# Layer 2's transfer queue: the read of a head's skewed rows placed ahead of the next head's store

### What is the reference?

```python
# L2: B = 8 items, T = 512 tokens, C = 128, H = 16 heads, d = 8
rel = jnp.tril(idx[:, None] - idx[None, :])
rk = embk[rel]                      # the table has 128 places; farther ones use its last
rv = embv[rel]
att = jnp.einsum('bhtd,bhsd->bhts', q, k) * scale + jnp.einsum('bhtd,tsd->bhts', q, rk)
att = jax.nn.softmax(jnp.where(causal[None, None], att, -jnp.inf), axis=-1)
y = jnp.einsum('bhts,bhsd->bhtd', att, v) + jnp.einsum('bhts,tsd->bhtd', att, rv)
```

### Which lines change?

In the loop over the heads `read_rel(k - 1)` is now issued ahead of `send_rel(k)`. No transfer, size, buffer or semaphore changes.

```diff
                 for k in range(2, HN + LEAD + 2):
+                    if k <= HN:
+                        read_rel(k - 1)
                     if k < HN:
                         send_rel(k)
-                    if k <= HN:
-                        read_rel(k - 1)
                     if 0 <= k - LEAD - 1 < HN:
                         send_band(k - LEAD - 1)
                     if 0 <= k - LEAD - 2 < HN:
                         read_band(k - LEAD - 2)
```

### What does the profiler show before the change?

The page is one execution under the profiler, slowest core; times in us unless marked ns, Lnnn a source line. Parts: engine busy times, 40 slices in busy tenths (PEclk is TensorE's granted clock), DMA queues, the critical chain, the costliest instruction groups (busy, mean ns, idle before and its releaser), DMA issues. The chain is left out here.

```text
span 543.3 us, 8589 instructions; the slowest of 8 cores (530.2 to 543.3 us)
## 1 busy us (share of the span) xinstructions
PE 456.6 (84%) x2948; PEld 327.7 (60%) x2948; DVE 312.3 (57%) x802; ACT 272.0 (50%) x661; POOL 70.1 (13%) x139
## 2 busy tenths in 40 slices
PE   3899999999997998972727876878859999999995
PEld 2476676666883798841514654555725666776665
DVE  1689989988746458365327556466326477720205
ACT  3466677766557466512227556566455222244440
POOL 2115423343220022124000000000010000000000
PEclk9999999999999989985767779787977999999998
DMA  5949000000005400029998988968873710000000
GB/s 130 256 106 325 3 22 19 21 20 1 21 21 149 143 0 1 1 53 234 194 164 184 188 190 175 191 153 192 233 237 97 150 17 1 1 5 0 1 0 21
DMA packets 67593, 53.24 MB, mean 98 GB/s; under 512 B 7807, under 2 KB 63147, under 8 KB 67243
## 3 DMA queue, kind: packets, MB, share of 16 engines
q1 hardware_dynamic: 67326, 52.67, 40.4%
q0 software_dynamic: 192, 0.01, 0.0%
q10 hardware_dynamic: 32, 0.01, 0.0%
HBM read 32.94 MB, written 19.66 MB: 97 GB/s over the span
## 5 line engine op out<-in xcount | busy, mean ns | idle before, releaser
L1752 ACT ACTIVATE c_prob<-c_pS,c_low 128x128 f32<-128x128 f32 (+1 forms) x64 | 34.1, 533 | 44.4 <-DVE c_low L1656 44.3
L2237 ACT ACTIVATE d_hid<-d_pX 128x512 f32<-128x512 f32 x32 | 18.9, 599 | 44.8 <-PE d_pX L2306 44.8
L2357 PE MATMUL d_pY<-d_probT,d_vz 128*128 128x512 f32 (+3 forms) x128 | 37.8, 439 | 0.0
L1858 PE MATMUL c_pS<-k_terms,q_terms 128*128 128x128 bf16 (+1 forms) x64 | 22.2, 352 | 18.5 <-ACT c_prob L1752 18.5
L1656 DVE CUSTOM_DVE_ANT_0 c_pS<-c_pS,c_rel 128x128 f32<-128x128 f32 (+1 forms) x32 | 11.3, 376 | 45.3 <-DMA c_rel<-rel_dram 34.2
L1864 PE MATMUL c_pT<-c_ident,c_prob 128*128 128x128 f32 x160 | 34.2, 319 | 2.1 <-ACT c_probT L1759 1.4
L2254 ACT ACTIVATE d_probT<-d_pX 128x512 f32<-128x512 f32 (+1 forms) x48 | 21.8, 526 | 24.2 <-PE d_pX L2350 24.2
L2317 PE MATMUL d_pX<-d_wdown,d_hid 128*128 128x128 f32 x256 | 33.3, 279 | 0.0
L2306 PE MATMUL d_pX<-d_xnT,wup 128*128 128x512 f32 x64 | 31.7, 608 | 0.2 <-ACT d_hid L2237 0.2
L2317 PEld LDWEIGHTS d_pX<-d_wdown,d_hid 128*128 128x128 f32 x256 | 30.6, 192 | 1.9 <-issue 1.0
L2357 PEld LDWEIGHTS d_pY<-d_probT,d_vz 128*128 128x128 f32 x128 | 23.0, 190 | 12.9 <-issue 7.6
(11 more groups left out here) (443 smaller groups left out, 1141.2 us busy)
## 6 DMA issues: line engine op xcount, KB each, us to landing
band_dram<-c_prob SPq DMA_DIRECT2D x32, 144.0 KB, 4.0
rel_dram<-c_by_place SPq DMA_DIRECT2D x16, 256.0 KB, 5.4
c_band<-band_dram SPq DMA_DIRECT2D x16, 256.0 KB, 5.0
c_rel<-rel_dram SPq DMA_DIRECT2D x26, 144.0 KB, 4.1
x_all<-x SPq DMA_DIRECT2D x8, 256.0 KB, 5.5
rel_dram<-a_cleared_rows SPq DMA_DIRECT2D x4, 512.0 KB, 6.7
band_dram<-a_cleared_rows SPq DMA_DIRECT2D x4, 512.0 KB, 6.9
ln_rows<-a_ln SPq DMA_DIRECT2D x8, 256.0 KB, 2.3
```

The source lines that it names most:

```text
L1752: act.activation(prob[:, h % 3, at_prob(n):at_prob(n) + k_of(n)], pS[:, n % SB, 0:k_of(n)], ACT.Exp, bias=low[:, n:n + 1], scale=-1.0, acc ...
L1858: pe.matmul(pS[:, n % SB, 0:k], qs[:, h, t * P:k], ks[:, h, 0:k], start=True, stop=True).then_inc(scored.sem, 1)
L2357: last = pe.matmul(pY[:, h // HH, u * P:S], v_at(u, h), probT[:, h % 3, at:at + S - u * P], start=(h % HH == 0 and u == 0), stop=(h % HH = ...
```

### How fast was the old version?

| what | value |
|---|---|
| time, median of 3 runs | 547.36 us |
| the profiled execution's own time | 545.07 us |
| its span on the slowest core, core 7 | 543.3 us |
| TensorE busy over the span | 84% |
| DMA share in 300 to 372 us, within layer 2's attention | 0.86, at 183 GB/s |
| granted TensorE clock in that stretch | 0.81 of full speed |
| the queue's waits for ScalarE's copy before the store (line 1508), 260 to 430 us | 19.9 us, 10 times |
| the queue's waits for a head's store before its read, lines 1518 and 1521, same stretch | 10.8 us, 4 times |

### What was expected?

The prediction took layer 2's rows going through DRAM to bound the kernel, in a queue loop of read issue and store landing: 547.4 + 1 (turns) + 3 (start), about 551 us, range 542 to 559.

### Faster or slower?

Change in run time: +2.0%.

The changed kernel took 558.84 us, the median of 4 runs (556.62 to 563.46); the kernel before, run beside it, 548.56 us (544.94 to 551.95). The ratio is 1.0199, with an interval of 1.0101 to 1.0297: about 2% slower, 11 us. Some executions of these kernels are disturbed on one die; ratios and intervals leave them out, and the one profile that fell into such an execution (the first try of the order from head 4 on) is not read.

What follows compares the result with a forecast made beforehand.

Steps and rivals of the forecast that it cites:

- The loop: On the sync queue: read's issue 1.9 us, gaps 0.1, store's landing 5.2, together 7.2 us a head against 6.8.
- 1 us for the turns: In layer 2's steady turns: about 6.9 us a head against 6.8, so 11 heads x 0.1 = 1 us lost.
- 3 us for the start: In the first turns: stores of heads 2 and 3 wait behind reads of heads 1 and 2; estimated loss 3 us.
- the transfers are less crowded when the queue waits: On the sync queue's turn: less crowding was to bring the 7.2 us a head down to about 6.9.
- The way to a faster kernel that was named: Stores land near 4.1 us, turn 6.1: 8 us gained against 3 lost, 542 us; faster by over 1%: chance 0.2.

### Why was the prediction right in its way and wrong in its size?

The main cause, shown: in the new order a head's store stands behind the read of the head before it, and the next read waits in the same queue until that store has landed. On every core each read from head 4 to head 14 started 0.02 us after its store's landing. This is a closed loop, and from head 3 to head 14 it turns in 7.58 us where the old order took 6.74 (means of the eight cores), 11 x 0.84 = 9.2 us. With the store issued by ScalarE, while reads still go as soon as their stores have landed, a turn took 6.93 us and the kernel 545.2 us beside 544.6 for the one before (ratio 1.0017, 0.9974 to 1.0060). Three quarters of the loss of a turn were gone with that; the rest of the time was made up by shorter first turns (18.1 us from the first read to that of head 3, against 22.4).

**The loop was forecast rightly, its length wrongly.** The forecast, 551 us, was the time before, 1 us for the turns and 3 us for the start. For the turn the prediction added the read's issue, the gaps and a landing of 5.2 us to 7.2 us a head, against 6.8 before, and then set it down to 6.9, "since the transfers are less crowded when the queue waits". This step failed: 11 turns cost 9.2 us in the trace, and not 1 us. The DMA engines were less busy (share 0.77 after 0.93), and the median landing fell too, from 6.3 to 5.5 us (all means of the cores). But the 5.2 us that was to fall further came from core 7, whose median was the lowest of the eight in the old order (5.2 to 7.0 us). In the new order the medians of the cores are 5.3 to 5.6 us, 5.6 on core 7, and 2.0 + 5.5 = 7.5 us is the turn. Without that step the same sum would have given 11 x 0.4 = 4.4 us for the turns and 555 us in all. That its 7.2 us came near the turn is partly luck: with the mean landing of the old order, 6.3 us, it would have been 8.3.

**A landing is no constant of a transfer.** In the new order it went with how far behind the read the store was issued: 0.45 us behind (the read as one transfer) it took 6.9 us, 2.0 us behind 5.5, and 3.0 us behind (three tiny transfers between) 4.0 to 4.4. The time from the start of the read to the landing of the store behind it is 7.3 to 7.5 us in all three (means of the cores), and the turns are 7.44, 7.58 and 7.52 us. So the turn does not follow the issue of the read: an issue time and a landing cannot be added as independent terms.

**The start was right in its way, and in its size by luck.** The forecast was an estimate of 3 us for the first turns, because the store of head 2 is held until the read of head 1 has gone. It went out 11.0 us after the first read in place of 5.3, and from the first read to that of head 3 the cores took 25.5 us against 22.4 in the mean; on core 7, whose rows the estimate came from, 25.2 against 24.1. With the new order in these turns alone the kernel was 0.9% slower (0.4 to 1.3%) with turns of 6.68 us, as before; with the new order from head 4 on alone it was 0.7% and 1.2% slower in two tries, with turns of 7.49 us in the second.

**A small part was not in the sum.** The last read, of head 15, waited for its store in the same way: it started 0.02 us after the landing (before, 0.57 us in the mean) and came 6.9 us after the read before it, against 5.6, 1.3 us more. Start, turns and end are 3.2 + 9.2 + 1.3 = 13.7 us from the first read to the last; from VectorE's first to its last addition it was 12.3 us, and on the clock about 11.

**The way to a faster kernel that was named did not open.** It needed landings near 4.1 us without a gap. With three tiny transfers ahead of the store the landing was 4.0 to 4.4 us, and the turn stayed at 7.52 us, because the store was issued as much later.

The Trainium skill, in "DMA: Bandwidth & Descriptors", section "Two DMAs through the same engine are not ordered", says that a transfer that reads what another wrote must be issued only after a wait for the first one's semaphore. No run here leaves this wait out; the trace shows what it costs in its new place, 33.8 us of the queue's time on core 7 at the reads of heads 3 to 15. The same page, section "Issuing engines are not separate DMA queues", says that issuing from several engines saves only the time that an engine takes to issue. The trace agrees: with the store issued by ScalarE it went out 1.7 us sooner after the start of the read, and the turn fell by less than that, 0.65 us, while the landing grew from 5.5 to 6.5 us. By the same section the transfers of all issuing engines run on the same DMA engines; no run here shows that by itself.

Open is what the read and the store pass through in those 7.5 us while the DMA engines are idle for a quarter of the time. Reading 160 KB more in one transfer did not lengthen it, but it also brought the store 1.5 us closer to the read, and the two were not tried apart. Open too is why the store issued by ScalarE landed 6.9 us after the start of the read and not 7.5: it left the order of the queue and the queue itself at once.

### What carries over to other kernels?

In a queue that waits in place, look for the wait that ends last in a turn under each order. An order that puts a transfer B behind A, where the next A waits for B's landing, makes a loop of both, even if A alone could go earlier. A landing that was measured in one place of the queue, or on one core, is a poor term for such a sum: here it was 4.2 to 6.9 us for the same store, by how close it stood behind the read, and 5.2 to 7.0 us from core to core. A wait that is short in the old order (the read for its store, 0.3 us in all in the steady turns of core 7) can become the one that sets the turn once the order changes (33.8 us).

### What did the runs show of the hardware that was not expected?

- Time between two issues was given back by the landing nearly whole: with the store 0.45, 2.0 and 3.0 us behind the read, its median landing was 6.9, 5.5 and 4.2 us (means of the cores; in the first of these the read was one transfer of 512 KB).
- 512 KB in one transfer of 512 rows of 1 KB did not make a turn longer than 352 KB in three transfers of shorter rows: 7.44 and 7.58 us (the store also stood 1.5 us closer to the read). In the same stretch of core 7 all transfers together moved 189 GB/s at a DMA share of 0.83, against 158 at 0.78:

```profile
300.00:372.00 72.00, 51.56 (x501) 36.38 (x501) 41.46 (x129) 40.90 (x127) 0.00 (x0) 0.85 0.83 189
```

- With the DMA engines less busy, stores landed sooner on seven of the eight cores but not on core 7: from 6.3 to 5.5 us in the mean of the medians at a share of 0.77 in place of 0.93, and from 5.2 to 5.6 us on core 7 at 0.78 in place of 0.86. The order changed too, so the share is not shown to be the cause.
